# Reordering the last pairs of an eight-pair attention kernel, and two fold copies moved from ScalarE to VectorE

## The edit

On ScalarE the exponentials of the keys of pair 7 stand ahead of the fold copy of pair 5, and the exponentials of the queries of pair 7 ahead of squares and centred output of pair 5; the fold copies of pairs 6 and 7 go. On TensorE the values of pair 7 and the context of pair 6 stand ahead of means and outputs of pair 5, and the folds of pair 7 ahead of the variance of pair 5. On VectorE the scaled values of pair 7 stand ahead of the query maximum, both masks and the means' step move, and the fold copies of pairs 6 and 7 are new there. `fold_copy` on VectorE does with a multiplication by rq what ScalarE did with its scale, from the same PSUM columns into the same tile.

```
 ScalarE
+            key_exp(PAIRS - 1)
             fold_copy(PAIRS - 3)
-            key_exp(PAIRS - 1)
+            query_exp(PAIRS - 1)
             squares(PAIRS - 3)
             centred(PAIRS - 3)
-            query_exp(PAIRS - 1)
-            fold_copy(PAIRS - 2)
-            fold_copy(PAIRS - 1)
             squares(PAIRS - 2)
 TensorE
             queries(PAIRS - 1)
+            values(PAIRS - 1)
+            context(PAIRS - 2)
             means(PAIRS - 3)
             outputs(PAIRS - 3)
-            values(PAIRS - 1)
-            context(PAIRS - 2)
             context(PAIRS - 1)
             folds(PAIRS - 2)
+            folds(PAIRS - 1)
             variance(PAIRS - 3)
-            folds(PAIRS - 1)
             means(PAIRS - 2)
 VectorE
+            def fold_copy(p):
+
+                dve.wait_ge(fold_done, 2 * TILES * (p + 1))
+                dve.wait_ge(rq_ready, p + 1)
+                dve.wait_ge(out_done, p - 1)
+                for image in range(2):
+                    last = nc.vector.tensor_scalar(fold[:, p % 2, image, :], o_of(p)[:, folded(image)],
+                                                   rq[:, p % 2, image:image + 1], None, ALU.mult)
+                last.then_inc(fold_ready, 1)
...
             last_key_sums()
+            key_norm(PAIRS - 1)
+            scale_values(PAIRS - 1)
+            query_max(PAIRS - 1)
+            mask_context(PAIRS - 2)
             minus_mean(PAIRS - 3)
-            key_norm(PAIRS - 1)
-            query_max(PAIRS - 1)
-            scale_values(PAIRS - 1)
             output_scale(PAIRS - 4)
-            mask_context(PAIRS - 2)
+            mask_context(PAIRS - 1)
+            fold_copy(PAIRS - 2)
             query_norm(PAIRS - 1)
-            mask_context(PAIRS - 1)
+            fold_copy(PAIRS - 1)
             finish(PAIRS - 4)
             variance_eps(PAIRS - 3)
```

## What the kernel has to compute

```
x    = _gn(x0)                                 # 32 groups
xn   = group_norm(x, gn1_w, gn1_b, 32)
q, k, v = split(qkv_w @ xn + qkv_b);  q = q * 16 ** -0.5
q_norm = softmax over the pixels;  k_norm = softmax over a head's 16 channels
context = k_norm @ v.T  per head;  out = context.T @ q_norm
out  = group_norm(out_w @ out + out_b, gn2_w, gn2_b, groups=1)
result = x0 + out + x
```

## The kernel as it stood

| | |
|---|---|
| three executions | 52.54, 52.71, 52.72 us |
| the profiled execution | 52.49 us, span 50.7 us |
| mean granted TensorE clock | 0.984 |
| busy: PE, weight loads | 42.6 us (84%), 31.3 us (62%) |
| busy: VectorE, ScalarE, GpSimd | 40.6 us (80%), 33.5 us (66%), 28.6 us (57%) |
| chain that ended last | PE 63%, DVE 25%, issue 6% of the span |

### One profiled run, no edit

How to read it: one execution, slowest core, us unless ns; L and a number is a source line. 1 busy time by engine, 2 the same in 40 slices (tenths; PEclk the granted TensorE clock), 3 DMA queues, 4 the chain that set the end, 5 groups by cost and what they waited for, 6 DMA issues and landing times.

```text
span 50.7 us, 1591 instructions
## 1 busy us (share of the span) xinstructions
PE 42.6 (84%) x511; PEld 31.3 (62%) x511; DVE 40.6 (80%) x132; ACT 33.5 (66%) x111; POOL 28.6 (57%) x66
## 2 busy tenths in 40 slices
PE   2999849899989599999999999999999985995000
PEld 2769448656677448866876884886698464834000
DVE  2056999999999995989999999999999698643830
ACT  0183799998586198777958949876494576468300
POOL 5000670088986988899875864884682790222500
PEclk9999999999999999999999999999999999999985
DMA  0598960000000000000110020020020000031122
GB/s 0 138 192 268 347 249 3 0 0 0 0 0 19 0 0 0 0 0 19 65 38 0 11 99 0 13 104 0 0 92 11 0 13 6 0 104 46 57 104 104
DMA packets 2688, 2.66 MB, mean 53 GB/s; under 512 B 244, under 2 KB 2680, under 8 KB 2680
## 3 DMA queue, kind: packets, MB, share of 16 engines
q1 hardware_dynamic: 2528, 2.49, 15.7%
q10 hardware_dynamic: 152, 0.07, 0.6%
HBM read 1.52 MB, written 1.05 MB: 51 GB/s over the span
## 4 chain that ended last, share of the span: by engine, by line
PE 63%; DVE 25%; issue 6%; ACT 1%; POOL 0%; DVEq 0%; ACTq 0%; POOLq 0%
PE o_ps L568 7%; PE o_ps L605 7%; PE q_ps L473 7%; PE o_ps L582 5%; PE v_ps L507 5%; PE q_ps L546 5%; PE k_ps L507 4%; PE q_ps L543 4%; PE v_ps L497 4%; PE k_ps L497 3%; PE o_ps L620 3%; PE o_ps L593 3%; DVE vs L795 3%; DVE res L856 3%; DVE kmx L752 3%
## 5 line engine op out<-in xcount | busy, mean ns | idle before, releaser
L292 POOL TENSOR_TENSOR orstd<-ve,minus_half 128x1 f32<-128x1 f32 x8 | 4.4, 553 | 6.7 <-DVE ve L838 6.7
L273 POOL TENSOR_TENSOR tree<-ek 128x256 f32<-128x256 f32 x7 | 5.1, 725 | 5.4 <-ACT ek L392 5.4
L402 ACT ACTIVATE eq<-q_ps,nqmax 128x256 f32<-128x256 f32 x16 | 7.4, 473 | 0.2 <-DVE nqmax L770 0.2
L415 ACT ACTIVATE fold<-o_ps,rq 128x65 f32<-128x65 f32 x14 | 3.6, 312 | 5.8 <-PE o_ps L582 5.8
L752 DVE TENSOR_REDUCE kmx<-k_ps 128x32 f32<-128x512 f32 x8 | 5.5, 682 | 0.7 <-PE k_ps L507 0.5
L795 DVE TENSOR_TENSOR vs<-v_ps,rks 128x512 f32<-128x512 f32 x8 | 5.5, 691 | 0.3
L507 PE MATMUL k_ps<-w_all,xn 64*128 64x128 f32 x64 | 5.0, 274 | 0.9 <-DVE xn L726 0.9
L473 PE MATMUL q_ps<-ones 128*128 128x512 f32 x12 | 4.7, 550 | 1.0 <-POOL ones L220 1.0
L761 DVE TENSOR_TENSOR ek<-k_ps,kmx 128x512 f32<-128x512 f32 x8 | 5.5, 681 | 0.1
L770 DVE TENSOR_REDUCE nqmax<-q_ps 128x2 f32<-128x512 f32 x8 | 5.4, 678 | 0.0
L426 ACT ACTIVATE osq<-o_ps,nb 128x256 f32<-128x256 f32 x7 | 3.3, 473 | 2.9 <-PE o_ps L605 2.0
(11 more groups left out here) (97 smaller groups left out, 102.0 us busy)
## 6 DMA issues: line engine op xcount, KB each, us to landing
out_dram<-res SPq DMA_DIRECT2D x8, 128.0 KB, 1.7
x_sb<-x_dram SPq DMA_DIRECT2D x1, 512.0 KB, 5.0
x_sb<-x_dram SPq DMA_DIRECT2D x2, 128.0 KB, 2.3
x_sb<-x_dram SPq DMA_DIRECT2D x1, 256.0 KB, 3.9
w_all<-weights_dram SPq DMA_DIRECT2D x1, 224.0 KB, 3.7
mats<-matrices_dram SPq DMA_DIRECT2D x1, 160.0 KB, 4.9
par_avg<-params_dram ACTq DMA_DIRECT2D x1, 67.0 KB, 2.5
brow<-b_qkv_dram ACTq DMA_DIRECT2D x1, 6.0 KB
```

Source lines behind the costliest of these rows:

```text
L273: nc.gpsimd.tensor_tensor(tree[:], e[:, :, 0:8], e[:, :, 8:16], ALU.add).then_inc(tree_step, 1)
L402: last = nc.scalar.activation(eq[:, p % 3, image, :], q_ps[:, image, 0, :], ACT.Exp, bias=nqmax[:, r, image:image + 1], accum_out=qs[:, p ...
```

## Timing with the edit

The edit saved 0.63% of the run time.

The changed kernel takes 52.46 us against 52.74 us (medians), a ratio of 0.9937 with a 95% interval of 0.9907 to 0.9966. Two further measurements of the same kernel gave 0.9989 (0.9955 to 1.0023) and 0.9979 (0.9956 to 1.0002). The mean of the three is 0.9968, a gain of about 0.17 us of 52.6; weighted by their intervals they give 0.9969 with about 0.0016 to either side, a gain of 0.08 to 0.25 us. The time was predicted at 52.47 with a gain of 0.24.

The account below looks back on a forecast made before the run. The tail's chain to nb of pair 7 was taken as the bound: 45.71 to 45.45 us, a gain of 0.26, taken as 0.24 for a doubt, so 52.71 becomes 52.47 us; range 52.10 to 52.85.

Parts of the forecast that it names:

- The head start: Tail, pair 7: key exponential at 38.42 us instead of 39.32, vs 1.07 us earlier, context(7) 0.91 us earlier.
- TensorE up to context(7): TensorE, values ahead of outputs: context(6) at 40.19 us, means(5) at 40.81, context(7) at 41.50, not held by vs(7).
- The copy's distance c: VectorE, from one 128x65 fold copy to the next: taken as 0.19 us, with 0.12 and 0.27 as ends.
- The new bound: VectorE's row with GpSimd's power in between sets nb of pair 7 at 45.45 us, later than TensorE's 45.29.
- rival 1: TensorE's order sets nb of pair 7 at 45.29 us: gain 0.42 us, time 52.29 us; chance 0.18.
- Rival 3: The whole head start arrives: fold(7) ends 1.07 us earlier and alone feeds the end, 51.64 us; chance 0.03.
- The moved maximum: Query maximum behind vs(7) on VectorE: alone costs 0.24 us; squares(5) at 42.80 us, their sum two microseconds later.
- The doubt of 0.1 us: An unnamed 0.07 us gap ahead of vs(7); one such gap in VectorE's new row would cost 0.1 us.

## Looking back

### Why the prediction was right

- **The head start** was sized right: key exponential 0.90 us earlier, vs(7) 1.15 (forecast 1.07), fold(6) 0.96 (forecast 0.91).
- **TensorE up to context(7)** was off in its parts and right in its sum. Weight loads run ahead of matmuls (those of means(5) started at 40.79, while context(6) ran from 40.33 to 41.02), so TensorE was ready for context(7) at 41.12, and context(7) did wait 0.29 us for vs(7), which I had excluded, and still started 0.23 earlier than I counted. folds(6) then waited 0.25 for the mask, which stands behind the query maximum on VectorE and which I had not counted. That the two misses cancel to 0.05 us at fold(6) is luck.
- **The copy's distance c**, the one price without a row, was 0.195 us against 0.19. The rule of the Trainium skill ("VectorE: DVE Perf Modes", section "The DRAIN you can't avoid") in its strict reading, no start before the pipe is empty, would have made it a whole duration, 0.27 by my estimate. A pair of copies fills 0.48 us with starts 0.195 apart, so each runs some 0.28 us and its successor starts some 0.09 before its end: the trace decides against the strict reading and fits the page's own remark that an instruction which is not held starts earlier.
- **The new bound**, VectorE's row with GpSimd's power in it, is shown by four runs: reordering it gains 0.26 us with TensorE untouched, relieving TensorE alone loses 0.34, two copies more cost 0.44, and four copies less gain 0.17, all in the measured times against the mean of the changed kernel; in the tail nb(7) moves by 0.38, 0.22, 0.38 and 0.12 us the same ways. The last of the four is not clear of noise in the times. TensorE's wait at variance(5), 0.62 us in the trace, was real and off the path, as forecast.
- **TensorE's order as a bound** (rival 1) was sized wrong. I took 0.69 us from nb(6) to nb(7) and had nb(7) at 45.29, 7.58 behind the shift. In the changed kernel outputs(7) follow outputs(6) by 0.55 (43.96 to 44.51), and with VectorE's order changed nb(7) comes at 7.40 = 6.85 + 0.55. Nor would cheap copies alone have led there: by the prediction's own times variance_eps(5) can't start before its variance is there at 43.84, so even at c = 0.12 VectorE's row sets nb(7) to 45.29. Rival 3 is out as well: fold(7) starts 1.01 us earlier (6.53 to 5.52 behind the shift), and 0.22 of it arrive.
- **The moved maximum** cost what was said: squares(5) two microseconds later, nb(6) 0.44 us earlier instead of more.
- The doubt of 0.1 us for a gap like the one ahead of vs(7) did not come true in the new row. My 0.24 for the tail stands at 0.23. The mean of the measured ratios is smaller, 0.17; the weighted interval, 0.08 to 0.25 us, holds both. That the time of 52.47 was hit to 0.01 us is luck: the kernel before, beside it, took 52.74 instead of 52.71, and the gain was 0.28 us in this measurement and 0.06 and 0.11 in the other two.

Not separated by a run: how much of the head start TensorE's order gives and how much VectorE's. Keys first alone give nothing, and with keys first and a part of VectorE's order, but not TensorE's, nb(7) came 0.35 us later than before.

### What to carry to other kernels

When a chain is pulled forward by a microsecond, work out what stands next to the instruction that ends it on its own engine: here, of 0.96 us of head start at fold(6), 0.22 reached nb(7), and a residual add and a small scale that waits for GpSimd, both not needed yet, held 0.38 of the rest. An idle stretch of another engine (0.62 us on TensorE) is no proof of a bound; taking it away made the kernel slower until VectorE's queue was put in order too. A copy goes to the engine whose queue has slack at that moment: here it took 0.195 us on either, and moving the copies back to ScalarE brought nb(7) 0.12 us forward.

### What the runs showed that I had not expected

vs(7) started at 3.96 us behind the keys' shift in two kernels whose reciprocal and query maximum came 0.21 us apart (the values ended at 3.34 in both), and no row names what held it.

The clock granted to TensorE fell from full to half speed (2.4 to 1.2 GHz) at different places behind the same work: in the kernel before it was still full in the window from 48 to 49 us, in the changed kernel 0.55 there. With the folds on ScalarE it fell before the last small matmuls, though TensorE had been busy for 0.60, 1.00 and 0.48 us in the three windows ahead; in the changed kernel, with 0.52, 1.00 and 0.53 us there, it stayed full over them. The window of the kernel with the folds on ScalarE (us; busy of each engine; then the clock, DMA share, GB/s), and its variance(7):

```profile
46.00:47.00 1.00, 0.46 (x2) 0.38 (x2) 0.37 (x3) 0.89 (x4) 0.59 (x2) 0.69 0.38 131
```
```profile
46.21 0.38 PEld L620 LDWEIGHTS k_ps<-ssq,mats 128*128 128x128 f32 x2 [0.41 <-ACT osq L426]
```

The granted clock is 0.69 in this window, and the two weight loads of variance(7) take 0.38 us, where they take 0.30 in the kernel before (at 46.56) and in the changed kernel (at 46.48). It can cost more. In the execution of the changed kernel that took 53.75 us the clock is 0.76 in the window from 47 to 48 us and 0.50 in the next, and the same two loads take 0.50:

```profile
47.59 0.50 PEld L618 LDWEIGHTS k_ps<-ssq,mats 128*128 128x128 f32 x2 [0.62 <-ACT osq L426]
```

nb(7) is at 7.77 there, against 7.78 above, but the last finish at 10.31 instead of 10.12: 0.19 of the tail's 0.23 us is gone. The profile taken with the third measurement, of 53.19 us, shows the same 0.50 and 10.31.

The executions behind the ratios fit this. In the second and third measurement those of the changed kernel with a mean granted clock below 0.965, 4 of 11 and 5 of 12, took 52.72 and 52.53 us in the mean, the others 52.41 and 52.30; the first measurement, with the largest gain, has none of them, and the kernel before, beside the second and third, 1 of 24 and 1 of 16. But a low mean clock can also come from the start of an execution. So that the fall of the clock is why the measured ratios show less than the tail's 0.23 us is argued, not shown, and what decides where it falls no run here shows.
